# Moving the first up projection of the second feed-forward between the last exponentials, and spreading its even rows with TensorE

**Profiler page.** The page is one execution under the profiler, slowest core; times in us unless marked ns, Lnnn a source line. Parts: engine busy times, 40 slices in busy tenths (PEclk is TensorE's granted clock), DMA queues, the critical chain, the costliest instruction groups (busy, mean ns, idle before and its releaser), DMA issues.

```text
span 232.8 us, 5961 instructions
## 1 busy us (share of the span) xinstructions
PE 203.7 (87%) x1734; PEld 106.4 (46%) x1734; DVE 194.2 (83%) x776; ACT 143.3 (62%) x255; POOL 106.0 (46%) x211
## 2 busy tenths in 40 slices
PE   0597999988956998998899999999998999999993
PEld 0457668465412332433343433434334344479663
DVE  4889969708799989999999999999999998837611
ACT  2262463624136877887769778688887796840540
POOL 3534314102948758777644355246442686403000
PEclk9999999999975579999999999999999999999999
DMA  6653200754344502551211122022200023202411
GB/s 186 165 180 94 93 0 0 244 161 139 131 143 150 185 13 69 178 189 53 71 54 44 43 69 70 2 69 68 70 2 2 1 91 109 79 3 47 137 45 45
DMA packets 21055, 20.33 MB, mean 87 GB/s; under 512 B 2086, under 2 KB 19884, under 8 KB 21036
## 3 DMA queue, kind: packets, MB, share of 16 engines
q1 hardware_dynamic: 20208, 19.57, 26.8%
q10 hardware_dynamic: 828, 0.53, 0.8%
HBM read 12.52 MB, written 7.37 MB: 85 GB/s over the span
## 4 chain that ended last, share of the span: by engine, by line
PE 57%; DVE 20%; issue 8%; DMA 5%; POOL 4%; SPq 2%; ACT 2%; DVEq 0%; POOLq 0%; ACTq 0%
PE PS L924 13%; PE PS L866 11%; DVE PS L1159 10%; PE PS L820 10%; PE PS L798 7%; PE PS L890 6%; DVE nmax L1159 4%; DMA x_sb<-in_L_attn_x 2%; PE PS L949 2%; PE PS L786 2%; PE PS L908 2%; DVE xn L1067 1%; DMA k_rows<-kp 1%; PE PS L845 1%; SPq L416 1%
## 5 line engine op out<-in xcount | busy, mean ns | idle before, releaser
L1159 DVE CUSTOM_DVE_ANT_0 PS<-PS,causal 128x512 f32<-128x512 f32 (+3 forms) x256 | 116.0, 529 | 9.6 <-PE PS L866 9.4
L709 ACT ACTIVATE PT<-PS 128x512 f32<-128x512 f32 x160 | 86.5, 597 | 19.3 <-PE PS L890 18.0
L866 PE MATMUL PS<-kb,qb 48*128 48x512 bf16 (+3 forms) x256 | 56.0, 323 | 6.8 <-DVE nmax L1159 3.9
L594 POOL TENSOR_SCALAR_AFFINE_SELECT PT<-PT 128x512 f32<-128x512 f32 x64 | 39.5, 639 | 44.3 <-ACT PT L709 44.0
L890 PE MATMUL PS<-qb,kb 51*128 51x128 bf16 (+3 forms) x256 | 54.5, 315 | 1.4 <-DMA qb<-nmaxT 1.1
L924 PE MATMUL PS<-PT,v_st 128*32 128x256 f32 (+2 forms) x640 | 51.2, 397 | 2.1 <-ACT yT_raw L723 1.7
L866 PEld LDWEIGHTS PS<-kb,qb 48*128 48x128 bf16 x256 | 18.8, 97 | 44.2 <-DVE nmax L1159 28.1
L1159 DVE DVE_READ_ACCUMULATOR2_ANT nmax<- 128x1 f32 x256 | 36.3, 142 | 0.0
L507 POOL TENSOR_TENSOR rstd<-var_eps,mhalf 128x4 f32<-128x4 f32 x12 | 12.4, 1035 | 46.8 <-DVE var_eps L1057 46.7
L820 PEld LDWEIGHTS PS<-w2e,hT 128*128 128x128 f32 x256 | 30.0, 192 | 2.0 <-issue 1.8
L820 PE MATMUL PS<-w2e,hT 128*128 128x128 f32 x256 | 30.6, 275 | 0.0
(11 more groups left out here) (92 smaller groups left out, 194.7 us busy)
## 6 DMA issues: line engine op xcount, KB each, us to landing
even_bc<-even_rows SPq DMA_DIRECT2D x8, 512.0 KB, 3.6
qb<-q_rows SPq DMA_DIRECT2D x32, 96.0 KB, 2.3
kb<-k_rows SPq DMA_DIRECT2D x32, 96.0 KB, 2.4
q_rows<-qp SPq DMA_DIRECT2D x4, 384.0 KB, 2.6
k_rows<-kp SPq DMA_DIRECT2D x4, 384.0 KB, 3.0
x_sb<-in_L_attn_x SPq DMA_DIRECT2D x4, 256.0 KB, 5.7
q_rows<-qp SPq DMA_DIRECT2D x4, 256.0 KB, 2.9
k_rows<-kp SPq DMA_DIRECT2D x4, 256.0 KB, 3.1
```

What stands on the lines that cost most here:

```text
L594: pool.affine_select(out=part, in_=part, compare_op=ALU.is_ge, fill=0.0, base=0, pattern=[[0, 4], [1, P]], channel_multiplier=-1).then_inc ...
L709: act.activation(PT[:, j % 2, c * 512:(c + 1) * 512], e_bank(j, c), ACT.Exp).then_inc(exp_done, 1)
L866: return pe.matmul(dst, rows_of(qb, hh, j, ROWS)[:, i * P:w], rows_of(kb, hh, j, ROWS)[:, 0:w])
L1159: return dve.tensor_tensor_reduce(out=src, in0=src, in1=causal[:, T - src.shape[1]:T], scale=-1.0, scalar=-NEG, op0=ALU.add, op1=ALU.min, ...
```

**Starting point.**

| | before |
|---|---|
| median of 3 runs | 234.36 us (234.26 to 234.66) |
| profiled execution, its own time | 234.53 us |
| its span in the profile | 232.8 us |
| TensorE matmul busy | 203.7 us (87% of the span) |
| VectorE busy | 194.2 us (83%) |
| ScalarE busy | 143.3 us (62%) |
| share of the chain that ended last: TensorE / VectorE / DMA | 57% / 20% / 5% |

**Computes.**

```python
def ffn(x, W1, b1, W2, b2, scale):          # x: (4, 512, 128)
    lt = x[:, 1:17, :]
    even, odd = lt[:, ::2, :], lt[:, 1::2, :]
    m1 = (even[:, :4, :, None] * odd[:, :4, None, :]).reshape(B, H, C)
    m2 = (even[:, 4:, :, None] * odd[:, 4:, None, :]).reshape(B, C, H)
    h = gelu(x @ W1.T + scale * einsum('bsd,bhd->bsh', x, m1) + b1)
    return h @ W2.T + scale * einsum('bsh,boh->bso', h, m2) + b2

x = x + 0.5 * ffn(layernorm(x), ...)
x = x + attention(layernorm(x), ...)
x = x + 0.5 * ffn(layernorm(x), ...)
```

**Change tried.** The four matmuls of `up(1, 0)` are taken apart. Three stand between the score chunks of the last exponentials (after S4, S6 and S8) and write the ring's banks 0, 2 and 3; the fourth stands after the last value products and writes bank 1. The first four even rows for the first sequence of the second feed-forward no longer come from `even_bc`: TensorE spreads them by four 128x128 matmuls with a broadcast column of the identity, into bank 3. `up(1, 1)` follows at once, `transposes(2, 2)` and `down(1, 0)` stand ahead of the last sequence's `proj_transposes`, and `proj(B - 1)` stands in the middle of `down(1, 1)`. `up(1, 2)` stands ahead of `transposes(2, 3)`. VectorE and ScalarE get the matching orders.

```diff
@@ -146,6 +146,7 @@
         w2_ps = PS[:, 7, :]
         b_ps = PS[:, 2, 0:HB + 2]
         even_ps = PS[:, 1, :].rearrange("p (k c) -> p k c", c=C)
+        even_last = PS[:, 3, :].rearrange("p (k c) -> p k c", c=C)
 
         q_ps, k_ps, v_ps = (([PS[:, n, :]] * (B - 2) + [PS[:, m, :]] * 2) for n, m in ((2, 4), (1, 5), (2, 6)))
         tq_ps = [PS[:, 0, :]] * (B - 2) + [PS[:, 3, :], PS[:, 7, :]]
@@ -328,7 +329,7 @@
 
             if at_end(b, j, what):
 
-                return [(mT_ok, NQ) if (j, what) == (QUADS - 1, "Y") else (s_max, S_CHUNKS * NQ)]
+                return [(gelu_done, HB * B + 1) if (j, what) == (QUADS - 1, "Y") else (s_max, S_CHUNKS * NQ)]
             n = turn(j, what)
             step = b + (j + later(what)) // QUADS
             while True:
@@ -376,6 +377,23 @@
         def split_k(eng, b, steps=range(3)):
             split(eng, b, kf, kp, kr, k_split, 4, steps)
 
+        def t_bank(f, b):
+
+            return PS[:, 6, :] if (f, b) == (1, 1) else t_ps[f]
+
+        def h_bank(g, i):
+
+            last = {B: (0, 2, 3, 1), B + 1: (4, 5, 6, 3), B + 2: (4, 5, 6, 3), B + 3: (4, 5, 6, 3)}
+            return PS[:, last[g][i], :] if g in last else h_ps[:, i, :]
+
+        def h_before(g, i):
+
+            if g == B:
+                return 0
+            if g == B + 1:
+                return HB * B + 3 if i == HB - 1 else 0
+            return HB * (g - 1) + i + 1
+
         def tiles(t, b):
             return t[:, bass.ds(b * NT, NT), :]
 
@@ -658,14 +676,14 @@
 
             def x_for_ffn(f, b):
                 g = B * f + b
-                x_transposed(ln(2 * f, b), t_ps[f], xT[:, g % 2, :], h_done, HB * (g - 1))
-
-            def gelu(g):
+                x_transposed(ln(2 * f, b), t_bank(f, b), xT[:, g % 2, :], h_done, HB * (g - 1))
+
+            def gelu(g, parts=range(HB)):
 
                 need(act, ffn2_done, g - 1)
-                for i in range(HB):
+                for i in parts:
                     act.wait_ge(h_done, HB * g + i + 1)
-                    act.activation(hT[:, g % 2, i, :], h_ps[:, i, :], ACT.Gelu, bias=b_cols[:, i:i + 1]
+                    act.activation(hT[:, g % 2, i, :], h_bank(g, i), ACT.Gelu, bias=b_cols[:, i:i + 1]
                                    ).then_inc(gelu_done, 1)
 
             def qk(b):
@@ -743,13 +761,14 @@
             x_for_ffn(1, 0)
             attention(B, [1])
             x_for_ffn(1, 1)
+            gelu(B, (0, 1))
             y_out(B - 1, 3)
-            gelu(B)
+            gelu(B, (2, 3))
             gelu(B + 1)
+            x_for_ffn(1, 2)
             proj_rows(B - 1)
-            x_for_ffn(1, 2)
+            gelu(B + 2)
             x_for_ffn(1, 3)
-            gelu(B + 2)
             gelu(B + 3)
 
 
@@ -767,11 +786,10 @@
                 pe.wait_ge(by_dim, 1)
                 pe.transpose(b_ps[:, HB:HB + 2], bqk_by_dim[:, :], ident[0:2, 0:2]).then_inc(wT_done, 1)
 
-            def spread_first():
-
-                pe.wait_ge(ln_head, 1)
+            def spread_first(bank):
+
                 for k in range(4):
-                    last = pe.matmul(even_ps[:, k, :], ident[:, 2 * k + 1:2 * k + 2].to_broadcast([P, P]), xn[:, 0, 0, :])
+                    last = pe.matmul(bank[:, k, :], ident[:, 2 * k + 1:2 * k + 2].to_broadcast([P, P]), xn[:, 0, 0, :])
                 last.then_inc(even_done, 1)
 
             def transposes(kind, b):
@@ -781,21 +799,34 @@
                 if (kind, b) == (2, 0):
 
                     pe.wait_ge(s_max, S_CHUNKS * NQ)
-                bank = tq_ps[b] if kind == 1 else t_ps[kind // 2]
+                if (kind, b) == (2, 1):
+
+                    pe.wait_ge(exp_done, E_CHUNKS * (NQ - 1) + 8)
+                if (kind, b) == (2, 2):
+
+                    pe.wait_ge(gelu_done, HB * B + 3)
+                bank = tq_ps[b] if kind == 1 else t_bank(kind // 2, b)
                 for i in range(NT):
                     last = pe.transpose(bank[:, i * P:(i + 1) * P], xn[:, b, i, :], ident[:, :])
                 last.then_inc(t_done, 1)
 
-            def up(f, b):
+            def up(f, b, parts=range(HB)):
                 g = B * f + b
                 pe.wait_ge(xT_ok, ln(2 * f, b) + 1)
                 if f == 1 and b == 0:
 
+                    pe.wait_ge(mT_ok, NQ)
+                if f == 1 and b == 1:
+
                     pe.wait_ge(exp_done, E_CHUNKS * NQ)
-                for i in range(HB):
-                    need(pe, gelu_done, HB * (g - 1) + i + 1)
+                for i in parts:
+                    need(pe, gelu_done, h_before(g, i))
+                    if g == B and i == HB - 1:
+                        pe.wait_ge(y_norm, PAIRS - 1)
+                    if g == B and i == 2:
+                        pe.wait_ge(w1_ok, HB * (g + 1))
                     pe.wait_ge(w1_ok, HB * g + i + 1)
-                    pe.matmul(h_ps[:, i, :], w1e[:, g % 2, i * P:(i + 1) * P], xT[:, g % 2, :]).then_inc(h_done, 1)
+                    pe.matmul(h_bank(g, i), w1e[:, g % 2, i * P:(i + 1) * P], xT[:, g % 2, :]).then_inc(h_done, 1)
 
             def down(f, b, parts=range(HB)):
 
@@ -846,7 +877,7 @@
                 last.then_inc(v_done, 1)
 
             transposes(0, 0)
-            spread_first()
+            spread_first(even_ps)
             for r in range(HB):
                 last = pe.transpose(w2_ps[:, r * P:(r + 1) * P], w2_raw[:, r * P:(r + 1) * P], ident[:, :])
             last.then_inc(wT_done, 1)
@@ -952,13 +983,15 @@
             PARTS = {"V": pv, "M": max_transposes, "Y": y_transposes,
                      "YT": proj_transposes, "PROJ": proj}
 
-            def attention(b, steps=range(QUADS)):
+            def attention(b, steps=range(QUADS), between={}):
                 for j in steps:
                     for what in STEPS[j]:
                         at, part = back(b, j, later(what)), what.rstrip("0123456789")
                         if part == "S":
                             if at or back(b, j, 2):
                                 scores(at, back(b, j, 2), int(what[1:]))
+                            if (j, what) in between:
+                                between[j, what]()
                             continue
                         if at is None:
                             continue
@@ -1014,23 +1047,27 @@
 
             attention(B, [0])
             transposes(2, 0)
-            attention(B, [1])
+            pe.wait_ge(mT_ok, NQ)
+            spread_first(even_last)
+            attention(B, [1], {(1, "S4"): lambda: up(1, 0, (0,)), (1, "S6"): lambda: up(1, 0, (1,)),
+                               (1, "S8"): lambda: up(1, 0, (2,))})
             pv(B - 1, 3, 0)
             pv(B - 1, 3, 1)
             pv(B - 1, 3, 2)
             transposes(2, 1)
             pv(B - 1, 3, 3)
             pv(B - 1, 3, 4)
-            up(1, 0)
+            up(1, 0, (3,))
+            up(1, 1)
             y_transposes(B - 1, 3)
-            up(1, 1)
+            transposes(2, 2)
+            down(1, 0)
             proj_transposes(B - 1)
-            transposes(2, 2)
+            down(1, 1, (0, 1))
             proj(B - 1)
-            down(1, 0)
-            down(1, 1)
+            down(1, 1, (2, 3))
+            up(1, 2)
             transposes(2, 3)
-            up(1, 2)
             down(1, 2)
             up(1, 3)
             down(1, 3)
@@ -1073,9 +1110,9 @@
 
             def even(g, part):
 
-                if (g, part) == (0, 0):
-                    dve.wait_ge(even_done, 1)
-                    return even_ps
+                if (g, part) in ((0, 0), (B, 0)):
+                    dve.wait_ge(even_done, 1 if g == 0 else 2)
+                    return even_ps if g == 0 else even_last
                 dve.wait_ge(even_in[g % 2], 16 * (g // 2 + 1))
                 return even_bc[:, g % 2, 4 * part:4 * part + 4, :]
 
@@ -1233,20 +1270,24 @@
             ln_statistics(2, 1, x2_sb)
             normalised(2, 0, x2_sb)
             ln_statistics(2, 2, x2_sb)
+            up_weights(1, 0)
             normalised(2, 1, x2_sb)
+            normalise(B - 1, 1)
             normalised(2, 2, x2_sb)
-            normalise(B - 1, 1)
-            weights(1, 0)
-            weights(1, 1)
+            up_weights(1, 1)
+            down_weights(1, 0)
+            down_weights(1, 1)
             normalise(B - 1, 3)
+            residual(1, 0, x2_sb, x_sb)
+            weights(1, 2)
             proj(B - 1)
             dve.wait_ge(x2_ok, B)
             ln_statistics(2, B - 1, x2_sb)
+            residual(1, 1, x2_sb, x_sb)
             normalised(2, B - 1, x2_sb)
-            for b in range(B):
-                residual(1, b, x2_sb, x_sb)
-                if b + 2 < B:
-                    weights(1, b + 2)
+            weights(1, B - 1)
+            residual(1, 2, x2_sb, x_sb)
+            residual(1, B - 1, x2_sb, x_sb)
 
 
 _INS = ['L0_attn_x', 'L0_attn_w_attn', 'L0_attn_b_attn', 'L0_attn_w_proj', 'L0_attn_b_proj', 'L0_ffn_W1', 'L0_ffn_b1',
```

**Estimate beforehand.** TensorE's matmuls, dense and in program order, were taken as the bound from 188 us on. Saved idle against spreading and cutting gave +0.15 us, a new wait +0.9 us: +1.05 us, 235.4 us, range 233.9 to 236.5 us.

**Outcome.** Change in run time: +1.6%.

| | before | with the change |
|---|---|---|
| median | 234.42 us (4 runs, 234.26 to 234.66) | 238.17 us (4 runs, 237.54 to 238.64) |
| ratio, 95% interval | | 1.0163 (1.0143 to 1.0183) |
| profiled execution: its own time, span | 234.53 us, 232.8 us | 237.54 us, 235.8 us |
| first transposes of the second feed-forward to the end of the last down | 40.9 us | 44.2 us |

The kernel is slower by 3.75 us, or 1.6%. The profiled execution with the change is the quickest of its four; its span is 3.0 us longer. The last line of the table is read from the chain of waits, from the four transposes of `transposes(2, 0)` (188.28 us before, 188.03 us after) to the end of the last down (229.18 and 232.20 us), and holds all that the change touches: 3.3 us.

The account below looks back on a forecast made before the run.

Parts of the forecast that it names:

- the cost of the cutting: In the second feed-forward's first up projection: cutting one block of up matmuls into four adds perhaps 0.1 us.
- TensorE bounds the stretch from 188 us on: From 188 us to the end: the chain runs almost wholly on TensorE, whose dense matmuls in program order set the time.
- the 0.74 us that TensorE idled: Most the move can save: 0.35 us ahead of a value product and 0.39 us around the last projection.
- The spreading: Even rows spread by four 128x128 matmuls on TensorE: adds 0.8 us, between 0.44 us and 1.16 us.
- the later last projection: Ahead of `up(1, 3)`: fourth sequence's weights need 9.8 to 10.15 us, TensorE has 9.24 us of work, so waits about 0.9 us.
- The way to the other side: Last even rows arrive a microsecond sooner, no wait forms, small gaps close: 233.7 us; chance of over 0.2% faster 0.20.
- the sum of +1.05 us: Whole change: 0.15 us from idle saved, spreading and cutting, plus 0.9 us of new wait, giving 235.4 us.

**Why the prediction was wrong.**

The main cause of the 3.75 us is the cutting of the first up projection into blocks between the last score chunks. With the four blocks put back together behind the value products, and all else of the change kept, the kernel took 235.37 us where the changed one took 238.17 us and the kernel before 234.42 us; in the traces the stretch from the first transposes of the second feed-forward to the end of the last down is 3.3 us longer with the change, and 2.0 of them go with that edit.

The step that failed is the cost of the cutting, which the prediction put down as "Cutting one block of up matmuls into four adds perhaps 0.1 us", with nothing for a wait ahead of the second sequence's up projection, `up(1, 1)`. The cutting costs three things, 2.3 us together.

- The blocks themselves. A block is two matmul instructions of 512 columns; it takes 1.05 us between other work and 0.88 us in a row (7.06 us for sixteen instructions). Both up projections took 7.87 us in pieces and 7.06 us together: 0.8 us.
- The neighbours. The score chunks from S4 on run side by side in pairs: four instructions take 0.33 to 0.56 us, two alone 0.32 us. An up block between S4 and S5 parts them. Alone the six chunks from S4 to S9 took 1.92 us, in pairs 1.40 us: 0.5 us. With the blocks moved between the pairs the chunks took 1.16 us and the kernel 236.31 us; the wait named next was also 0.56 us shorter there, so the 1.9 us that the kernel gained are not the pairs' alone.
- The cover that was taken away. Before, `up(1, 0)` kept TensorE busy for 3.6 us while ScalarE copied the second sequence's rows and VectorE built its `w1e`. With three of the four blocks moved ahead, one block of 1.12 us stands there, and TensorE waits 1.03 us. The chain is long because VectorE's odd column and first `w1e` instruction take 0.71 and 1.3 us during GpSimd's bias additions. With these held back the odd column took 0.23 us and the four `w1e` instructions 1.14 us, the wait was gone, and the stretch was 0.8 us shorter (median 237.26 us, too near to the changed kernel's to tell by itself). The meeting with GpSimd is not new. In the kernel before, `w1e` took even longer, and it cost nothing under the 3.6 us of `up(1, 0)`:

```profile
197.52 0.25 DVE L1087 TENSOR_SCALAR odd_s<-xT,scale_bc 128x8 f32<-128x8 f32 x1 [0.91 <-ACT xT L657]
197.81 3.11 DVE L1094 SCALAR_TENSOR_TENSOR w1e<-even_bc,odd_s,w1T 128x128 f32<-128x128 f32 x4
```

The Trainium skill, page "SBUF — State Buffer", section "Who interferes with whom", says that a VectorE instruction with two inputs in SBUF contends with a GpSimd instruction that reads SBUF. The trace agrees for the first `w1e` instruction, whose inputs `even_bc` and `w1T` both lie in SBUF: GpSimd's third addition ends at 203.36 us, the instruction at 203.51 us. The odd column ends in the same way, at 202.15 us, behind GpSimd's second addition near 202.1 us (199.63 + 2 x 1.24), though it has one tensor and one scalar column as inputs; by which of its operands it is held no run here shows.

Point by point, the rest of the prediction:

- That TensorE bounds the stretch from 188 us on held for the kernel before, but not for the changed one, where TensorE waits twice, for 1.03 and 0.83 us. That the move can win only the 0.74 us that TensorE idled was right in kind and low in size. Both gaps closed (0.35 us ahead of a value product, 0.39 us around the last projection), and standing within other matmuls the projection took 0.89 us (in the run with the blocks together and the projection earlier) where it had taken 1.16 us after a wait.
- The spreading was put at 0.8 us; it took 0.89 us. Alone on the kernel before it cost 0.46 us (ratio 1.0025, 1.0001 to 1.0049), which is near 0.89 us less the closed gap of 0.35 us.
- That the later last projection makes TensorE wait about 0.9 us ahead of `up(1, 3)` was right: 0.83 us, with 9.2 us of TensorE's work behind the projection as forecast. That the size fits so well is in part luck. From the projection's end to the weights it took 9.5 us in place of 9.8: VectorE, busy with the third sequence's weights, picked the projection up 0.2 us late, and from the issue of the even rows' DMA to the weights it took 3.9 us in place of 4.3. With the blocks together the latter took 4.3 us again and the wait was 1.23 us. With the projection and VectorE's layer norm moved earlier the wait was gone and the kernel took 237.08 us.
- The way to the other side, no wait and small gaps closed, did not happen. With the blocks together and the projection earlier the kernel took 234.27 us, ratio 0.9987 (0.9967 to 1.0008): no difference that can be measured.

So the sum of +1.05 us had 0.1 us where pieces, parted pairs and the wait ahead of `up(1, 1)` cost 2.3 us. With these it comes to about 3.3 us, which is what the traces show; the medians show 3.75 us, and putting the blocks together gave 2.0 us in the traces and 2.8 us in the medians. The changed kernel's runs lie between 237.5 and 238.6 us, its trace is of the quickest, and no run says what the slower ones add; that stays open.

**What to carry to other kernels.**

Here TensorE was full, so filling gaps of ScalarE's exponentials with its work won nothing, and moved work is not free: price it by what it does to its own row of instructions, to the neighbours that ran side by side, and to the chain that it used to hide where it stood. Before a block is moved away, look for the next instruction behind it and ask which engines must have finished by then, with the shorter cover. Where a piece must go between small matmuls, put it between the pairs that run together.

**What the runs showed of the hardware.**

- A VectorE instruction on tiny operands was held for the length of a whole GpSimd instruction: the odd column (128x8) took 0.23 us with GpSimd silent, 0.71 us with the change and 1.29 us with the up blocks together, where it began just as GpSimd's second addition did, at 197.4 us, and ended with it. The rows of that last kernel:

```profile
196.19 3.72 POOL L530 TENSOR_TENSOR x_sb<-x_sb,b_bc 128x512 f32<-128x512 f32 x3
197.42 1.29 DVE L1123 TENSOR_SCALAR odd_s<-xT,scale_bc 128x8 f32<-128x8 f32 x1 [3.75 <-ACT xT L675]
```

- Moving GpSimd's additions moved the time that VectorE is held: it went from the odd column and `w1e` to `w2e`, whose eight instructions took 5.71 us in place of 2.92 us. What it costs hangs on the cover: TensorE lost 1.03 us ahead of `up(1, 1)`, and only 0.2 us at the next down.
- A lone block of two fp32 matmul instructions of 512 columns cost about 0.2 us more than in a row (1.05 against 0.88 us). The Trainium skill, page "TensorE: Matmul & The Clock Gate", section "Step-by-step: what each phase is for", says that the drain of one matmul overlaps the fill of the next and that an isolated one cannot hide it. The trace agrees in direction; that the drain costs the 0.2 us is not shown by any run.
